# Attention scores scaled by the negated query step on their way out of PSUM

### What is the reference?

```python
q = _fq_sym(q, axis=-1)          # one step per row and head
k = _fq_sym(k, axis=-1)
v = _fq_sym(v, axis=2)
attn = jnp.einsum('bhqd,bhkd->bhqk', q, k)
attn = jax.nn.softmax(attn.astype(jnp.float32), axis=-1)
attn = _fq_unsigned(attn, axis=-1)   # step = row maximum / 255
out = jnp.einsum('bhqk,bhkd->bhqd', attn, v)
return out @ Wp + bp
```

### What was edited?

VectorE multiplies the scores by the negated query step (an operand per partition, indexed by the row tile at run time) as it takes them out of PSUM, and keeps their minimum; GpSimd makes the bias in one operation (the smaller of two minima, plus ln 255) and no longer copies the steps of a row tile; ScalarE takes exp(-x + bias) with a constant scale. VectorE waits once, at the start, for the negated steps. The tensor `NQ` and the semaphores `maxed` and `unit_in` are gone.

```diff
--- before.py
+++ after.py
@@ tensors of attention @@
-        top = t.sb("top", [P, HEADS, 2])
-        nbias = t.sb("nbias", [P, HEADS, 2])
+        low = t.sb("low", [P, HEADS, 2])
+        nbias = t.sb("nbias", [P, HEADS])
...
@@ TensorE: scores @@
-                    pe.wait_ge(maxed, 2 * unit(q, h) + half - 1)
+                    pe.wait_ge(scaled, 2 * unit(q, h) + half - 1)
...
@@ VectorE @@
             nc.vector.tensor_scalar(NQS[:], g.QS[:], -1.0, None, ALU.mult).then_inc(nqs, 1)
+            dve.wait_ge(nqs, 2)
...
-                        nc.vector.tensor_scalar(SS[:, h % RING, half * HALF:(half + 1) * HALF], pS[:, half, :], 1.0, None,
-                                                ALU.mult, ALU.max, accum_out=top[:, h, half:half + 1]).then_inc(maxed, 1)
+                        nc.vector.tensor_scalar(SS[:, h % RING, half * HALF:(half + 1) * HALF], pS[:, half, :],
+                                                NQS[:, bass.ds(q, 1), h:h + 1].rearrange("p a h -> p (a h)"), None,
+                                                ALU.mult, ALU.min, accum_out=low[:, h, half:half + 1]).then_inc(scaled, 1)
...
@@ GpSimd @@
-                    if h == 0:
-                        nc.gpsimd.tensor_copy(NQ[:], row_tile(NQS, q)).then_inc(unit_in, 1)
-                        hold(unit_in, q + 1)
-                    hold(maxed, 2 * u + 2)
-                    nc.gpsimd.tensor_scalar(nbias[:, h, 0:1], top[:, h, 0:1], top[:, h, 1:2], NQ[:, h:h + 1], ALU.max,
-                                            ALU.mult).then_inc(scaled, 1)
-                    hold(scaled, u + 1)
-                    nc.gpsimd.tensor_scalar(nbias[:, h, 1:2], nbias[:, h, 0:1], LN255, None, ALU.add).then_inc(biased, 1)
+                    hold(scaled, 2 * u + 2)
+                    nc.gpsimd.tensor_scalar(nbias[:, h:h + 1], low[:, h, 0:1], low[:, h, 1:2], LN255, ALU.min,
+                                            ALU.add).then_inc(biased, 1)
...
@@ ScalarE @@
-                                         bias=nbias[:, h, 1:2],
-                                         scale=g.QS[:, bass.ds(q, 1), h:h + 1].rearrange("p a h -> p (a h)"),
+                                         bias=nbias[:, h:h + 1], scale=-1.0,
                                          accum_out=total[:, h:h + 1]).then_inc(exped, 1)
```

More of the change, by code:

```diff
@@ L1099, in attention @@
         ET = t.sb("ET", [P, RING, NT // 2, 2, P], F16)
-        top = t.sb("top", [P, HEADS, 2])
-        nbias = t.sb("nbias", [P, HEADS, 2])
+        low = t.sb("low", [P, HEADS, 2])
+        nbias = t.sb("nbias", [P, HEADS])
         total, inv = t.sb("total", [P, HEADS]), t.sb("inv", [P, HEADS])
-        NQS, NQ = t.sb("NQS", [P, NT, HEADS]), t.sb("NQ", [P, HEADS])
+        NQS = t.sb("NQS", [P, NT, HEADS])
         ON = t.sb("ON", [P, D])
@@ L1111, in attention @@
         ep_in = [t.sem(f"ep_in{k}") for k in range(RING)]
[L1112 to L1115, removed]
+        w_in, b_in, waited, held, nqs, next_in = (
+            t.sem(k) for k in ("w_in", "b_in", "waited", "held", "nqs", "next_in"))
+        scored, scaled, biased, exped, unpacked, weighed = (
+            t.sem(k) for k in ("scored", "scaled", "biased", "exped", "unpacked", "weighed"))
         inverted, normed, o_turned, ot, projected, gained, x_biased, stats = (
```

### Where does the old version spend its time?

The page is one execution under the profiler, slowest core; times in us unless marked ns, Lnnn a source line. Parts: engine busy times, 40 slices in busy tenths (PEclk is TensorE's granted clock), DMA queues, the critical chain, the costliest instruction groups (busy, mean ns, idle before and its releaser), DMA issues. The chain is left out here.

```text
span 1564.8 us, 26213 instructions
## 1 busy us (share of the span) xinstructions
PE 1124.1 (72%) x7536; PEld 532.7 (34%) x7536; DVE 1155.7 (74%) x1984; ACT 956.9 (61%) x1042; POOL 786.1 (50%) x919
## 2 busy tenths in 40 slices
PE   1222378959978946777777777777777775999997
PEld 0111133324434403333333333333333332444443
DVE  6999688936667858889898888889888886333332
ACT  4776276842223657787777778777777873443332
POOL 2444000002325038898988889888988993000000
PEclk9999999989988958888878888878888886999999
DMA  8100373455544965555555555555545545324332
GB/s 347 42 27 14 99 200 97 131 162 124 111 101 89 253 172 103 110 102 104 103 102 104 100 107 102 107 101 104 103 98 107 104 97 152 76 70 90 96 93 74
DMA packets 474694, 175.09 MB, mean 112 GB/s; under 512 B 444448, under 2 KB 464928, under 8 KB 473504
## 3 DMA queue, kind: packets, MB, share of 16 engines
q1 hardware_dynamic: 461984, 153.28, 44.0%
q10 hardware_dynamic: 10944, 12.72, 2.4%
q0 software_dynamic: 1728, 8.65, 1.8%
HBM read 47.59 MB, written 16.91 MB: 41 GB/s over the span
## 5 line engine op out<-in xcount | busy, mean ns | idle before, releaser
L1251 DVE TENSOR_SCALAR_CACHE_REDUCE at_SS<-at_pS 128x1024 f32<-128x1024 f32 x512 | 603.6, 1222 | 97.0 <-ACT at_E L1342 51.7
L1342 ACT ACTIVATE at_E<-at_SS,at_nbias,QS 128x2048 uint8<-128x2048 f32 x256 | 536.9, 2097 | 161.0 <-POOL at_nbias L1300 160.8
L1308 POOL CAST at_ET<-at_EP 128x2048 f16<-128x2048 uint8 x256 | 484.0, 1891 | 18.6 <-issue 2.0
L1178 PE MATMUL at_pS<-KT,at_QT 128*128 128x512 bf16 x1024 | 371.6, 451 | 124.0 <-DVE at_SS L1251 100.8
L1190 PEld LDWEIGHTS at_pO<-VI,at_ET 128*128 128x128 f16 x4096 | 177.2, 101 | 265.2 <-POOL at_ET L1308 134.3
L1190 PE MATMUL at_pO<-VI,at_ET 128*128 128x32 f16 x4096 | 189.5, 181 | 67.7 <-POOL at_ET L1308 66.5
L1447 PE MATMUL f_pG<-KT,f_XT 128*128 128x512 f16 (+1 forms) x768 | 156.6, 364 | 11.4 <-DMA f_XT<-f_XP 9.9
L1178 PEld LDWEIGHTS at_pS<-KT,at_QT 128*128 128x128 bf16 x1024 | 73.1, 104 | 209.8 <-DVE at_SS L1251 151.4
L802 PE MATMUL kv_pKV<-kv_wkv,kv_CT 128*128 128x512 f32 x256 | 113.3, 602 | 12.4 <-DMA kv_CT<-in_ctx_cols 12.3
L1447 PEld LDWEIGHTS f_pG<-KT,f_XT 128*128 128x128 f16 x768 | 75.4, 98 | 92.4 <-DMA f_XT<-f_XP 11.1
L1519 DVE TENSOR_TENSOR f_HF<-f_SG,f_pG 128x1408 f32<-128x1408 f32 x16 | 25.9, 1621 | 106.8 <-ACT f_SG L1482 106.8
(11 more groups left out here) (202 smaller groups left out, 1431.1 us busy)
## 6 DMA issues: line engine op xcount, KB each, us to landing
f_raw<-in_w POOLq DMA_DIRECT2D x12, 704.0 KB, 4.6
wkv_rawW<-in_w SPq DMA_DIRECT2D x2, 4096.0 KB, 18.7
q_scratch<-qr_QT SPq DMA_DIRECT2D x16, 512.0 KB, 3.1
at_QT<-q_scratch ACTq DMA_DIRECT2D x64, 128.0 KB, 2.9
w_scratch<-f_tern ACTq DMA_DIRECT2D x12, 352.0 KB, 2.3
KT<-w_scratch SPq DMA_DIRECT2D x1, 4224.0 KB, 12.8
X<-in_x SPq DMA_DIRECT2D x4, 1024.0 KB, 7.8
wkv_C<-in_ctx_cols SPq DMA_DIRECT2D x8, 512.0 KB, 4.1
```

Of the source, the lines that this page charges most:

```text
L1178: ins = nc.tensor.matmul(pS[:, half, 512 * w:512 * w + 512], QT[:, h, :], g.KT[:, h, lo:lo + 512], start=True, stop=True)
L1251: nc.vector.tensor_scalar(SS[:, h % RING, half * HALF:(half + 1) * HALF], pS[:, half, :], 1.0, None, ALU.mult, ALU.max, accum_out=top[:, h ...
L1308: nc.gpsimd.tensor_copy(ET[:, r], EP[:, r].bitcast(U8).rearrange("p c (q b) -> p c b q", b=2)).then_inc(unpacked, 1)
L1342: nc.scalar.activation(E[:, h % RING].rearrange("p (c q b) -> p c b q", b=2, q=P), SS[:, h % RING, :].rearrange("p (c b q) -> p c b q", b= ...
```

### How fast was the old version?

| | |
|---|---|
| time, median of 3 runs (lowest, highest) | 1572.13 us (1569.23, 1573.56) |
| the profiled execution: its time, its span | 1566.57 us, 1564.8 us |
| busy share of the span: TensorE, VectorE, ScalarE, GpSimd | 72%, 74%, 61%, 50% |
| mean granted TensorE clock (share of full speed) | 0.899 |
| GpSimd busy in slices of 1/40 of the span, in tenths, slices 16 to 33 of the attention | 8 or 9 |
| VectorE there | 8 or 9 |
| ScalarE there | 7 or 8 |

### Did it help?

Faster: a run takes 4.7% less time than it did.

The changed kernel takes 1496.35 us (median of 4 runs, 1495.91 to 1499.0) against 1571.32 us for the kernel before in the same comparison: a ratio of 0.953, 95% interval 0.951 to 0.954. It is faster by 75 us.

What follows compares the result with a forecast made beforehand. VectorE with TensorE's stalls was to limit: 2.35 + 0.16, about 2.51 us, plus 0.10 makes 2.61 us a unit. Gaining 0.25 us a unit, 64 us in 256 units less a few, gives 1512 us, range 1482 to 1545 us.

Steps and rivals of the forecast that it cites:

- GpSimd sets the pace before the change: Attention: GpSimd spends 2.69 us of each 2.86 us unit, almost never waiting for another engine; ScalarE idles 107.5 us.
- VectorE takes over as the limit: Attention after the change: VectorE with TensorE's stalls limits at about 2.51 us a unit; GpSimd would have 2.27 us left.
- the 0.42 us a unit: GpSimd's second bias operation and its wait, taken off; 107 us over 256 units if nothing else took over.
- The per-partition operand makes VectorE's reductions longer: VectorE in the attention: 0.10 us a unit added for operand, run-time address and engines holding each other up.
- VectorE's own work a unit, put at 2.35 us: VectorE in the attention: busy 49.3 of 60 us, 0.82 of 2.86 us, including each row tile's normalization.
- VectorE's waits for TensorE, 0.16 us a unit, should stay: Attention: VectorE's 28.8 us idle for TensorE in 175 units was to remain after the change.
- feared the reverse: TensorE's clock, granted at 0.83: a denser stretch could lower it and lengthen stalls, leaving only some 25 us gain.
- The way to a slower kernel, reductions longer by 0.3 us: VectorE reductions stretched by the per-partition operand: 3.1 us a unit, about 1635 us; chance of any slower result 0.03.

### Why was the prediction right, point by point?

The prediction was 1512 us, within 1482 to 1545 us; 1496.35 us was measured. The main cause is the one that it named. GpSimd's own sequence set the pace of the attention, and the change takes a second bias operation of 222 ns and a wait of 195 ns out of it in each of 256 units (a unit is 128 queries of one head). Put back alone, a second operation with its wait made the changed kernel 37.8 us slower (1534.14 us). With GpSimd's short sequence alone, VectorE multiplying by a constant and ScalarE taking its scale from a column, so that their instructions were as long as before, the kernel took 1461.1 us.

- *GpSimd sets the pace before the change: right.* From 700 to 1200 us its first bias operation waited 3.0 us for VectorE, while ScalarE waited 107.5 us for its bias. In the changed kernel GpSimd waits 38.9 us for VectorE there, and with the two operations put back it waits for no other engine ahead of the first (0.0 us from 700 to 1150 us). That the remaining first operation would shrink as well, from 381 to 286 ns with one operand fewer, the prediction didn't count; with VectorE as the limit this moved no sum.
- *VectorE takes over as the limit, so that not all of the 0.42 us a unit is gained: right.* A unit fell from 2.83 to 2.54 us, 0.29 us, with VectorE busy 59.6 of 60 us.
- *The per-partition operand makes VectorE's reductions longer: right, but too little was set apart for it.* The prediction added 0.10 us a unit for this and for engines holding each other up. The operand alone costs 59 ns on each of two reductions, 0.12 us a unit. With a constant in its place (the query step left out) the kernel took 1464.08 us, 32.3 us less, and 512 reductions 60 ns shorter come to 31 us. Little is left for engines holding each other up: VectorE idled 3.8 us in 392 reductions.
- *VectorE's own work a unit, put at 2.35 us: too low.* It was read from one stretch of 60 us. Over the whole attention of the kernel before VectorE was busy 627.8 of 725.2 us, 2.45 us a unit; with the constant operand, where VectorE idled 2.1 us in 371 reductions, the attention took 1190.8 - 570.1 = 620.7 us, 2.42 us a unit. The operand's 0.12 us on top makes the 2.54 us of the changed kernel.
- *VectorE's waits for TensorE, 0.16 us a unit, should stay: wrong.* The waits went from 42.4 us in the whole attention to 0.7 us, so 256 x 0.16 = 41 us were kept that aren't there. The two terms above were too low, by 0.02 and 0.07 us a unit, and hid more than half of it: the sum was 2.61 us a unit, 2.54 us was measured. That the forecast came within 16 us is in part luck, errors of opposite sign.

What those waits were shows in stretches of 2 us of the kernel before (length, busy us of TensorE, its weight loads, VectorE, ScalarE, GpSimd, then TensorE's granted clock):

```profile
1000.00:1002.00 2.00, 1.28 (x20) 0.75 (x20) 1.64 (x5) 1.45 (x3) 1.74 (x3) 1.00 0.28 55
1002.00:1004.00 2.00, 0.67 (x10) 0.27 (x8) 1.64 (x3) 2.00 (x7) 1.74 (x4) 1.00 0.75 162
1004.00:1006.00 2.00, 1.85 (x3) 0.67 (x4) 0.38 (x2) 2.00 (x3) 1.80 (x3) 0.51 0.68 131
1006.00:1008.00 2.00, 2.00 (x22) 1.07 (x21) 0.92 (x1) 1.80 (x3) 1.94 (x2) 0.64 0.27 53
```

and in two rows of the timeline (start, duration, idle before in brackets):

```profile
1004.15 2.05 PE L1202 MATMUL at_pP<-at_wp,at_OT 128*128 128x512 f32 x2 [1.06 <-issue]
1007.09 1.23 DVE L1251 TENSOR_SCALAR_CACHE_REDUCE at_SS<-at_pS 128x1024 f32<-128x1024 f32 x1 [2.71 <-PE at_pS L1178]
```

TensorE was busy only 0.67 of 2 us, then its clock fell to 0.51 of full speed, the 1.2 GHz level, just as the projection's large multiplications came (two took 2.05 us), and VectorE stood still for 2.71 us until the next scores. But GpSimd's column stays at 1.74 to 1.94 us through all of it: the rings of four units between the engines held work enough, and the stall cost GpSimd nothing. The same stretches of the kernel after:

```profile
1000.00:1002.00 2.00, 1.02 (x13) 0.60 (x11) 1.97 (x5) 1.77 (x3) 1.85 (x3) 1.00 0.69 131
1002.00:1004.00 2.00, 1.65 (x22) 0.96 (x21) 2.00 (x5) 1.52 (x2) 1.37 (x2) 1.00 0.68 131
1004.00:1006.00 2.00, 1.35 (x20) 0.88 (x19) 2.00 (x3) 1.18 (x5) 1.94 (x2) 1.00 0.59 113
1006.00:1008.00 2.00, 1.35 (x17) 0.79 (x18) 2.00 (x5) 2.00 (x3) 1.77 (x3) 1.00 0.29 84
```

TensorE is busy at least 1.02 us in each, and the clock stays at 1.00, the 2.4 GHz level; over 100 us stretches of the attention it is 0.90 to 0.93, against 0.81 to 0.86 before. The prediction feared the reverse, that denser work would lower it. With the two GpSimd operations put back VectorE's waits for TensorE were there again (31.0 us in 33 pieces), so they come with GpSimd's pace. That VectorE's waits follow from the fall of the clock is read from such rows; it wasn't tried by itself, and why the clock fell less in the changed kernel isn't shown. The higher clock isn't where the gain comes from: the changed kernel took 1495.91 us at a mean clock of 0.897 and 1496.74 us at 0.929.

- *The way to a slower kernel, reductions longer by 0.3 us:* the true size was 0.06 us, and by estimate it would have had to be some 0.2 us for the gain to vanish: a unit may grow by 2.83 - 2.54 = 0.29 us, 0.15 us a reduction, on top of those 0.06 us.

### What carries over to other kernels?

Where one engine waits for nothing and the others wait for it, what is taken off its unit counts until the next engine sets the pace, even where it works on one value per partition: here a second operation and the wait ahead of it, 0.42 us in each of 256 units, cost 37.8 us when put back alone, and not 107 us, because VectorE stood close behind. Before moving work off it, add up what the next engine needs for a unit in a stretch without idle time, and price the move on that engine; here the operand that made the short sequence possible took back 32 of some 110 us. Another engine's waits that fall inside slack, like VectorE's for TensorE here, need not stay as a cost: ask whether the pace that made them is the one being removed.

### What did the runs show of the hardware?

- A per-partition operand with a run-time index made the VectorE reduction of 128x1024 f32 out of PSUM 59 ns longer (1221 to 1280 ns), and put 1.20 to 1.21 us in place of 1.15 us between the starts of two. The index's 240 register instructions of 46 ns in VectorE's queue showed as no gap between reductions; operand and index weren't tried apart.
- The exponential of 128x2048 took 2097 ns with its scale from a column with a run-time index, 2098 ns from a fixed column, 2006 ns with a constant: 91 ns for the column. The Trainium skill's page "ScalarE: Activation LUTs", in the section "What ACT_TABLE_LOAD costs", gives about 93 ns for each such operand; the trace agrees.
- GpSimd's operation on one value per partition took 218 to 222 ns with constants only, 286 ns with one operand from a column, 381 ns with two. A dependent operation began 195 ns after the end of the one before it.
